# Four buffers for the shared network's rows, and an arena laid out so that gate/up weights of 13 of 32 pairs load inside the loops

### Which function is being tuned?

```python
# layer a: RWKV-like mixing, 4 sequences of 512 tokens, 256 features
h = _layer_norm(x, ln1_g, ln1_b); hh = _time_shift(h)
k, v, r = (mix(h, hh, m) @ W.T for ...)
x = x + jax.nn.sigmoid(r) * wkv(k, v) @ Wo.T
h = _layer_norm(x, ln2_g, ln2_b); hh = _time_shift(h)
x = x + sigmoid(mix(h, hh) @ Wcr.T) * (silu(mix(h, hh) @ Wkey.T) @ Wval.T)
# expert network: 64 experts, top 6 (grouped), capacity 48, width 96
topk_w, topk_ids = _grouped_topk(x @ gate_w, bias)
y = routed(silu(x[e] @ w_gate[e]) * (x[e] @ w_up[e]) @ w_down[e]) weighted, summed by token
shared = _silu(x @ ws_gate) * (x @ ws_up) @ ws_down
x = y + shared
# layer b: retention (q, k, v, g projections, causal decay, rms norm, output projection),
# then the same expert network once more
```

### What does the change do?

The rows of the shared network get four places: two in `slot_out` and two in the `sh_halves` tiles, whose contents have been used by then; one semaphore counts all four stores. In the arena, the last eight pairs' gate/up weights lie where data of the loops lie that is used up earlier (mixed inputs and `dk`, `e2`, `sr` in the first loop; replicas, `y2_next` and `wT` in the second). These loads (8 x 384 KB) are issued inside the closing part of both loops, in the first loop those of the first five pairs too. Down weights are loaded behind `y_raw` as before. The load of the retention weights (`w3`) is cut in four: one part at the start, two inside the first loop's closing part, one behind the shared network's gate/up product.

```diff
@@ -37,11 +37,12 @@
 TURNS = PAIRS // RING
 BEHIND = 3
 FIRST = RING - BEHIND
-LAST_EARLY = FIRST
 WZ = E + 2 * F
 W3 = 3 * KB * HV + HV // P * D + 2 * SUB * 2 * D
 REP = N + P
 TURNED = (SEQS - 1) * KB * T
+WVAL = KB * (5 * D + HID)
+W1 = WVAL + HB * D
 OUTSIDE = 3.0e38
 TAKEN = -3.0e38
 
...
@@ -109,23 +110,23 @@
 
         arena = sb("arena", [P, 22528])
         take = carve(arena)
+        mix = take(3, KB, T)
+        dk = take(KB, T)
+        e2 = take(KB, T)
+        sr = take(KB, T)
         x_all = take(N // P, D)
         xin = take(SUB, D)
         xhat = take(SUB, D)
         hT = take(KB, T + 2)
         dT = take(KB, T)
-        mix = take(3, KB, T)
         cmix = take(2, KB, T)
-        dk = take(KB, T)
-        e2 = take(KB, T)
-        sr = take(KB, T)
         kkT = take(HB, T)
         cr = take(SUB, D)
         take = carve(arena)
         rep = take(4, SUB, D)
         y2_next = take(SUB, D)
+        wT = take(KB, T)
         y2 = take(SUB, D)
-        wT = take(KB, T)
         qkr = take(SUB, 2 * D)
         rot = take(2, 2, 2 * D)
         vtok = take(SUB, HV)
...
@@ -137,12 +138,12 @@
         osq = rot.rearrange("p a b c -> p (a b) c")
         ogT = qkT
         take = carve(arena)
+        wgu_last = take(RING, 2 * KB * 2 * F)
         xg = take(RING, ROW)
         pair_temps = take(2 * KB * P + 4 * F + 2 * P)
         slot_out = take(RING, D)
 
         wgu_first = take(FIRST, 2 * KB * 2 * F)
-        wgu_last = take(RING, 2 * KB * 2 * F)
         wdn_first = take(FIRST, 2 * D)
         wdn_last = take(RING, 2 * D)
         take = carve(pair_temps)
...
@@ -151,7 +152,6 @@
         h2 = take(2, F)
         h2T = take(2, P)
         sh_hT = carve(pair_temps)(2, T)
-        sh_out = slot_out.rearrange("p (b s) d -> p b s d", s=SUB)
         take = carve(arena)
         rep_all = take(SEQS, 4, SUB, D)
 
...
@@ -219,11 +219,10 @@
             xt_done xgT_ready gu_done sg2_ready h2_ready ht_done h2T_slots down_done out_ready
             fin_ready fin_stored gated""".split()
         S = {n: sem(n) for n in names}
-        apart_loaded = [sem(f"apart_loaded{k}") for k in range(RING)]
+        first_loaded = [sem(f"first_loaded{k}") for k in range(FIRST)]
         wt_loaded = [sem(f"wt_loaded{k}") for k in range(RING)]
         gathered = [sem(f"gathered{k}") for k in range(RING)]
         scattered = [sem(f"scattered{k}") for k in range(RING)]
-        sh_stored = [sem(f"sh_stored{k}") for k in range(2)]
         rep_loaded = [sem(f"rep_loaded{r}") for r in range(4)]
         half_loaded = [[sem(f"half_loaded{half}_{r}") for r in range(4)] for half in range(2)]
         fin_loaded = [sem(f"fin_loaded{b}") for b in range(SEQS - 1)]
...
@@ -272,10 +271,11 @@
             return zT[:].rearrange("p k t -> p (k t)")[:, which * SUB * F:(which + 1) * SUB * F]\
                         .rearrange("p (s f) -> p s f", f=F)
 
-        def shared_stored(engine, layer):
-
-            for k in range(2):
-                engine.wait_ge(sh_stored[k], 32 * (layer + 1))
+        def shared_out(b):
+
+            if b < 2:
+                return slot_out[:, b * SUB:(b + 1) * SUB]
+            return sh_halves[:, b - 2].rearrange("p b s f -> p (b s f)")[:, 0:SUB * D].rearrange("p (s d) -> p s d", d=D)
 
         def half_rows(dram, i, base=0):
 
...
@@ -299,9 +299,15 @@
                              (slots_s, slots), (causal_s, causal), (blocks_s, blocks), (gnorm_s, gnorm)):
                 sp.dma_start(dst[:], src).then_inc(S["consts_loaded"], 16)
 
+            def load_gu(pair, wgu, loaded):
+                sp.dma_start(wgu, w_gu[bass.ds(pair, 1)].rearrange("a p n -> p (a n)")).then_inc(loaded, 16)
+
+            def load_down(pair, wdn, loaded):
+                sp.dma_start(wdn, w_down[bass.ds(pair, 1)].rearrange("a p n -> p (a n)")).then_inc(loaded, 16)
+
             def load_pair(pair, wgu, wdn, loaded):
-                sp.dma_start(wgu, w_gu[bass.ds(pair, 1)].rearrange("a p n -> p (a n)")).then_inc(loaded, 16)
-                sp.dma_start(wdn, w_down[bass.ds(pair, 1)].rearrange("a p n -> p (a n)")).then_inc(loaded, 16)
+                load_gu(pair, wgu, loaded)
+                load_down(pair, wdn, loaded)
 
             def load_ring(turn, k):
                 load_pair(turn * RING + k, wgu_ring[:, k, :], wdn_ring[:, k, :], wt_loaded[k])
...
@@ -311,16 +317,16 @@
                 for k in range(RING):
                     load_ring(1 if k < FIRST else 0, k)
 
-            def load_first(layer):
-                sp.wait_ge(S["y_raw"], 2 * SEQS * (layer + 1))
+            def load_first_gu():
                 for k in range(FIRST):
-                    load_pair(k, wgu_first[:, k, :], wdn_first[0:F, k, :], apart_loaded[k])
-
-            def load_last(layer, ks):
-                for k in ks:
-                    if k < FIRST:
-                        sp.wait_ge(apart_loaded[k], 64 * layer + 32)
-                    load_pair((TURNS - 1) * RING + k, wgu_last[:, k, :], wdn_last[0:F, k, :], apart_loaded[k])
+                    load_gu(k, wgu_first[:, k, :], first_loaded[k])
+
+            def load_last_gu():
+                for k in range(RING):
+                    load_gu((TURNS - 1) * RING + k, wgu_last[:, k, :], S["lasts_loaded"])
+
+            def load_w3(lo, hi):
+                sp.dma_start(wregion[:, lo:hi], w3[:, lo:hi]).then_inc(S["w3_loaded"], 16)
 
             def store_base(b, p, layer):
                 sp.wait_ge(S["y_raw"], p * 2 + 2)
...
@@ -348,13 +354,16 @@
             def store_last(layer):
 
                 store_base(SEQS - 1, SEQS * (layer + 1) - 1, layer)
-                load_first(layer)
-                store_rows(SEQS - 1, SEQS * (layer + 1) - 1)
-                load_last(layer, range(LAST_EARLY))
+                if layer:
+                    load_first_gu()
+                for k in range(FIRST):
+                    load_down(k, wdn_first[0:F, k, :], first_loaded[k])
                 if layer == 0:
                     sp.wait_ge(S["sh_gu_done"], SEQS - 1)
-                    sp.dma_start(wregion[:, 0:TURNED], w3[:, 0:TURNED]).then_inc(S["w3_loaded"], 16)
-                load_last(layer, range(LAST_EARLY, RING))
+                    load_w3(0, TURNED)
+                store_rows(SEQS - 1, SEQS * (layer + 1) - 1)
+                for k in range(RING):
+                    load_down((TURNS - 1) * RING + k, wdn_last[0:F, k, :], S["lasts_loaded"])
 
             def stream_pairs(layer):
                 def next_pair(turn, k):
...
@@ -385,12 +394,17 @@
                 sp.dma_start(b[N:, :].rearrange("(n p) d -> p n d", p=P),
                              zero[:, None, :].to_broadcast([P, 2 * REP // P - N // P, D])).then_inc(S["zeroed"], 16)
             fill_ring()
+            load_w3(W1, W3)
             with sp.Fori(0, SEQS - 1) as b:
                 store_prep(b, b, 0)
+            sp.wait_ge(S["o_done"], 2 * SEQS)
+            load_last_gu()
             sp.wait_ge(S["cr_done"], SEQS)
             load_turned(0)
+            load_first_gu()
+            load_w3(TURNED, WVAL)
             sp.wait_ge(S["kv_done"], 2 * SEQS)
-            sp.dma_start(wregion[:, TURNED:], w3[:, TURNED:]).then_inc(S["w3_loaded"], 16)
+            load_w3(WVAL, W1)
             store_last(0)
             stream_pairs(0)
             scatters_over(0)
...
@@ -408,7 +422,9 @@
                 store_prep(b - 1, b + (SEQS - 1), 1)
             store_prep(SEQS - 2, 2 * SEQS - 2, 1)
             sp.wait_ge(S["g_done"], SUB * SEQS)
+            sp.wait_ge(S["y2_ready"], SEQS)
             load_turned(1)
+            load_last_gu()
             store_last(1)
             stream_pairs(1)
             last_loads(sp, (0, 1))
...
@@ -509,7 +525,7 @@
                 for k in range(RING):
                     gather(k)
                 pool.wait_ge(S["yb_stored"], 16 * SEQS * (layer + 1) + 16)
-                shared_stored(pool, layer)
+                pool.wait_ge(S["sh_stored"], 16 * SEQS * (layer + 1))
                 pool.wait_ge(S["zeroed"], 64)
                 turn_step(0, True, False)
                 with pool.Fori(1, TURNS - 1) as turn:
...
@@ -587,12 +603,10 @@
 
             def shared_rows(layer, b):
                 act.wait_ge(S["sh_down_done"], SEQS * layer + b + 1)
-                if b >= 2:
-                    act.wait_ge(sh_stored[b % 2], 32 * layer + 16)
-                act.activation(sh_out[:, b % 2], bank[:, SH_DOWN[b]:SH_DOWN[b] + 2, :].rearrange("p c (s d) -> p (c s) d", d=D),
+                act.activation(shared_out(b), bank[:, SH_DOWN[b]:SH_DOWN[b] + 2, :].rearrange("p c (s d) -> p (c s) d", d=D),
                                ACT.Copy).then_inc(S["sh_out_ready"], 1)
                 act.wait_ge(S["sh_out_ready"], SEQS * layer + b + 1)
-                act.dma_start(seq_rows(acc[layer][1], b), sh_out[:, b % 2]).then_inc(sh_stored[b % 2], 16)
+                act.dma_start(seq_rows(acc[layer][1], b), shared_out(b)).then_inc(S["sh_stored"], 16)
 
```

(13 more changed lines are left out.)

### What does the profiler show before the change?

One profiled execution on the slowest core, in us unless ns is written; L12 is line 12 of the kernel. 1 busy time (PEld: TensorE's weight loads), 2 busy tenths in 40 slices (PEclk: granted clock), 3 DMA queues, 4 the chain that ended last, 5 costly groups with the idle time before them and its releaser, 6 DMA issues.

```text
span 817.6 us, 11023 instructions
## 1 busy us (share of the span) xinstructions
PE 637.2 (78%) x3188; PEld 403.5 (49%) x3188; DVE 477.3 (58%) x1467; ACT 280.4 (34%) x577; POOL 246.6 (30%) x190
## 2 busy tenths in 40 slices
PE   2689989999997297989499999999987567787500
PEld 1346746558586143433147666576565563333200
DVE  5344788787688043334564758878667852333306
ACT  1445164371517142321033254452441524223200
POOL 0102002012011337877032302311210143777720
PEclk9979999999999686677699999999998887779955
DMA  9991100100249928844691004100103593794469
GB/s 309 376 285 33 53 0 32 51 33 0 84 174 313 332 60 222 216 61 55 188 328 37 26 26 134 38 15 33 52 1 110 171 297 114 195 234 63 58 175 366
DMA packets 68077, 109.35 MB, mean 134 GB/s; under 512 B 7336, under 2 KB 46743, under 8 KB 67520
## 3 DMA queue, kind: packets, MB, share of 16 engines
q1 hardware_dynamic: 51104, 88.11, 33.3%
q0 software_dynamic: 11264, 12.31, 10.0%
q10 hardware_dynamic: 5664, 8.39, 2.9%
HBM read 77.35 MB, written 35.65 MB: 138 GB/s over the span
## 4 chain that ended last, share of the span: by engine, by line
PE 37%; DVE 21%; DMA 14%; issue 10%; DVEq 7%; POOL 5%; ACT 4%; POOLq 0%; ACTq 0%; SPq 0%
PE bank L810 10%; PE bank L802 6%; PE bank L991 6%; DMA acc<-arena,dst_ring 6%; DMA acc<-arena 4%; POOL acc L477 3%; PE bank L965 3%; DMA arena<-acc 2%; PE bank L1104 2%; DVE firsts L1274 2%; POOL arena L471 2%; DMA arena<-zrows,src_ring 2%; DVEq L1278 2%; PE bank L954 1%; PE bank L981 1%
## 5 line engine op out<-in xcount | busy, mean ns | idle before, releaser
L1460 DVE SCALAR_TENSOR_TENSOR arena<-arena,bank 64x96 f32<-64x96 f32 x128 | 40.1, 313 | 138.1 <-ACT arena L680 137.1
L810 PE MATMUL bank<-wregion,arena 128*128 128x256 f32 x512 | 115.2, 384 | 2.7 <-DVE arena L1361 2.7
L802 PE MATMUL bank<-arena,wregion 128*128 128x512 f32 x224 | 103.3, 615 | 7.7 <-DVE arena L1180 4.5
L810 PEld LDWEIGHTS bank<-wregion,arena 128*128 128x128 f32 x512 | 97.6, 192 | 19.9 <-DVE arena L1361 3.5
L477 POOL DMA_INDIRECT acc<-arena,dst_ring x64 | 95.4, 1490 | 32.3 <-issue 20.9
L991 PE MATMUL bank<-wregion,arena 128*128 128x512 f32 x192 | 89.5, 612 | 5.4 <-ACT arena L760 2.8
L471 POOL DMA_INDIRECT arena<-zrows,src_ring x64 | 64.4, 1006 | 59.9 <-issue 40.3
L954 PE MATMUL bank<-ident_s,arena 128*128 128x128 f32 x128 | 33.7, 357 | 52.7 <-ACT arena L592 27.5
L802 PEld LDWEIGHTS bank<-arena,wregion 128*128 128x128 f32 x224 | 43.1, 197 | 60.7 <-issue 48.9
L991 PEld LDWEIGHTS bank<-wregion,arena 128*128 128x128 f32 x192 | 35.8, 194 | 47.4 <-issue 38.7
L954 PEld LDWEIGHTS bank<-ident_s,arena 128*128 128x128 f32 x128 | 15.8, 169 | 84.0 <-issue 84.0
(11 more groups left out here) (191 smaller groups left out, 1087.9 us busy)
## 6 DMA issues: line engine op xcount, KB each, us to landing
wgu_ring<-w_gu SPq DMA_DIRECT2D x38, 384.0 KB, 5.0
arena<-w_gu SPq DMA_DIRECT2D x26, 384.0 KB, 8.3
acc<-zero SPq DMA_DIRECT2D x4, 2304.0 KB, 17.0
arena<-acc SPq DMA_DIRECT2D x18, 512.0 KB, 6.8
wdn_ring<-w_down SPq DMA_DIRECT2D x38, 192.0 KB, 6.1
zrows<-zW SPq DMA_DIRECT2D x8, 640.0 KB, 3.7
arena<-w_down SPq DMA_DIRECT2D x26, 192.0 KB, 9.4
acc<-ybuf SPq DMA_DIRECT2D x8, 512.0 KB, 3.0
```

The lines of the kernel that those rows point to most:

```text
L802: last = pe.matmul(bank[:, dst + m, :], w[:, kb, at + m * P:at + (m + 1) * P], src[:, kb, :], start=(kb == 0), stop=(kb == KB - 1))
L810: last = pe.matmul(bank[:, dst + s // 2, (s % 2) * D:(s % 2 + 1) * D], lhs(s, kb), w[:, kb, :], start=(kb == 0), stop=(kb == blocks_in - 1))
L1460: last = dve.scalar_tensor_tensor(out=h2[rows, j % 2, :], in0=sg2[rows, j % 2, :], scalar=w, in1=bank[rows, 2 + j % 2, F:2 * F], op0=ALU.m ...
```

### How fast was the old version?

| what | before |
|---|---|
| median of 3 runs (lowest, highest) | 818.28 us (817.24, 823.02) |
| the profiled execution's own time / its span | 819.39 us / 817.6 us |
| PE, DVE, ACT, POOL busy | 637.2, 477.3, 280.4, 246.6 us |
| mean granted TensorE clock | 0.882 |
| last loop step and first handover to the pairs | about 225 to 288 us |
| second one | about 620 to 681 us |
| gate/up weights of one pair, into the arena | 384 KB, x26, 8.3 us from issue to landing |
| down weights of one pair, into the arena | 192 KB, x26, 9.4 us |
| a shared-network row block to DRAM (ACT's queue) | 512 KB, x8, 9.2 us |
| turned rows, one sequence (`wregion<-zturned`) | 512 KB, x6, 5.3 us |

### What happened to the run time?

Run time went down by 2.4%.

The changed kernel takes 800.68 us in the median of 4 runs (797.51 to 806.01), the kernel before 819.85 us (4 runs, 817.24 to 823.02): ratio 0.9758, 95% interval 0.9726 to 0.9791, so about 19 us or 2.4% faster. The profiled execution took 801.58 us, with a span of 799.6 us (817.6 before).

The account below looks back on a forecast made before the run. It took both handovers to be bound by transfers, with row stores slowed by full queues (314 GB/s, DMA 0.99 busy). Gains of 12 us at the first and 7 us at the second gave 818.3 - 19 = 799 us, range 793 to 807.

Parts of the forecast that it names:

- The time, 799 us in 793 to 807: Whole kernel: both handovers' gains reach the end, 818.3 - 19 = 799 us; faster by over 1% given 0.93.
- Four buffers remove that wait.: Both handovers: third and fourth shared-row blocks no longer wait for a free buffer, behind stores of 19.82 and 12.56 us.
- both parts: Both handovers: four buffers remove the wait; moved gate/up weights take 5.1 and 3.1 MB away, 16 and 10 us at 314 GB/s.
- First handover: PE at 273, VectorE's first product at 279, 12 us gained.: First loop to pairs: PE starts at about 273 instead of 287.6; VectorE's product, after all stores land, at 279 instead of 290.94.
- The landing of the stores: First handover: all four stores land at 278 to 280 us, with 2.1 MB stores and 1 MB gathers and rest weights.
- Second handover: PE 7.4 us earlier, of which 7 us stay.: Second loop to pairs: the same sum puts PE at 673 instead of 680.4 us, of which 7 us stay.
- Both gains should reach the end.: After the handovers: pairs run at GpSimd's and the scatters' unchanged pace, so 818.3 - 19 = 799 us.
- The early loads fit.: Sync queue, free from 221.6: 3.1 MB (10 us) ahead of the turned rows still lets them land before PE's 242.86.

### Why the prediction came out, and which of its steps did not

The main cause of the gain is that 13 and 8 gate/up weight blocks of 384 KB each (5.1 and 3.1 MB) left the handover, the stretch between a loop's last rows and the first expert pair, for one in which the DMA engines had moved only 93 GB/s (first loop) and 119 GB/s (second loop). With these loads moved and two row buffers kept, the kernel took 800.68 us, the same median as the whole change (before: 821.82 us in that comparison); with four buffers and all loads in their old places, it took 825.76 us, 0.5% more than the kernel before.

**The time, 799 us in 793 to 807.** It was 800.68 us. Direction, size and range held, the closeness in part by luck, as two errors of 5 and 6 us cancelled (below).

**"Four buffers remove that wait."** The wait on ScalarE did go, but as a cause of gain this step failed. In the kernel before, ScalarE's copy waited for a store that took 19.8 us, and the chain of waits named exactly this wait. But the buffer was late only because the store was slow, and the store was slow because of what else was in the queues. During those 19.8 us the sync queue moved 4.49 MB, the stores' queue 1.53 MB (queue, packets, MB, share; kernel before, 266.6 to 286.4 us):

```profile
q1 hardware_dynamic: 1424, 4.49, 67.9%
q10 hardware_dynamic: 1535, 1.53, 24.2%
q0 software_dynamic: 384, 0.58, 9.7%
```

The stores were first held up whole and then had the smaller part of the engines. The first store was issued at 264.42 us, and up to 269.4 us its queue moved nothing, while the sync queue moved 1.33 MB (kernel before, 264.4 to 269.4 us):

```profile
q1 hardware_dynamic: 569, 1.33, 105.1%
```

In the same 5 us the changed kernel moved 1.05 MB for the first two stores (the stores' queue):

```profile
q10 hardware_dynamic: 1056, 1.05, 62.0%
```

From 269.4 us on the queues ran side by side; from 276 to 278 us, for example, the sync queue moved 0.37 MB, GpSimd's 0.18 MB and the stores' 0.13 MB. By the Trainium skill (DMA: Bandwidth & Descriptors, Queues, rings and completion order) each DMA engine goes round the queue rows that have work, packet by packet. The trace agrees with that from 269.4 us on; for the 5 us before, it shows one queue alone, and no run here shows why. Without the weights the same stores landed in 3.0 to 4.1 us (the line of the store, changed kernel):

```profile
DMA to landing us min/median/max: 3.0/3.0/4.1
```

and before in 2.9 to 19.8 us:

```profile
DMA to landing us min/median/max: 2.9/9.2/19.8
```

The prediction named both parts and priced only their sum, so this mistake did not show in the time.

**First handover: PE at 273, VectorE's first product at 279, 12 us gained.** PE's start was forecast as two copies of 1.03 us behind the last down product. But the third copy ran beside that product (from 268.87 us), the last one ended at 271.66, and PE's first transposition began at 271.76, 15.9 us earlier than before (287.61) and not 14.5. PE's second transposition then waited for the second gather, which the sum had no term for, and began at 273.73. The landing of the stores was mis-sized: it was forecast for 278 to 280 us, with 2.1 MB of stores and 1 MB of gathers and rest weights under way. From 264.5 to 275.9 us the queues moved the 2.10 MB of stores, but only 0.36 MB of gathers and 0.04 MB of weights, and had slack (DMA share 0.70 from 265 to 274 us). The last store was issued at 271.69 and the product came at 275.93, 15.0 us earlier instead of 12. The first scatter moved by 15.1 us.

**Second handover: PE 7.4 us earlier, of which 7 us stay.** Measured from the loop's last rows, PE began 9.3 us earlier (37.3 us behind them instead of 46.5) and the first scatter came 9.3 us earlier; with the second handover's loads alone moved, and two buffers, the time fell by 10.8 us. The same two terms were mis-sized: the last store was down 3.8 us after its issue, and VectorE's product came 41.2 us after the last rows instead of 49.9.

**"Both gains should reach the end."** Not in full. The two handovers gave 24.4 us in the traces and 18.0 us reached the end of the span. 2.8 us went in the first layer's pairs and the step behind them, and 4.2 us in the second loop; 0.8 us came back in the second layer's pairs. The 1.9 us in the first layer's pairs (92.5 us instead of 90.6) need not belong to the change: with only the second handover's loads moved, those pairs took 92.6 us too. In the second loop, one iteration took 62.1 us instead of 56.2, with TensorE at a lower granted clock (0.76 from 520 to 540 us, 1.00 before). The chain of the changed kernel in that stretch:

```profile
529.31 2.49 PE bank L1117 x16
531.80 1.81 PE bank L1090 x4
```

The kernel before has 1.93 us and 0.93 us for the same groups. The same loads with two buffers, and the same loads with the retention weights late, ran that iteration in 56.2 us at a clock of 1.00. So early loads do not by themselves bring the slow stretch. Whether they make it likelier stays open: it is in 2 of 4 traces of kernels with the first handover's loads early, and in none of 4 with them late. So the total agreed with the forecast by luck in part: two handovers that gained 5 us more than forecast met about 6 us that were lost on the way.

**The early loads fit.** Right. The turned rows, behind 3.1 MB of weights in the same queue, did not hold PE: PE's product that reads them began at 242.90 us (242.86 before), and GpSimd's first gather at 268.07 (268.02).

### What carries over to other kernels?

When the chain of waits names a buffer, look at how long the transfer that frees it takes, and at what it shares the queues with: a 512 KB store that lands in 3 us on free queues and in 20 us in a backlog needs less traffic beside it, not more buffers. Split such a change before believing either half; here one half was the whole gain and the other, by itself, cost 0.5%. Bulk loads belong in stretches where the DMA row is low and the compute row full, even if that takes a new layout of memory to free their place early.

### What did the runs show of the hardware that had not been expected?

Taking away a wait of PE can slow the stage behind it. With four buffers alone PE began two pairs early, stalled for 7.87 us, and then ran them at gate/up products of 1.55 us, where the kernel before reached 0.87 us with the third pair. PEclk was 0.59 from 288 to 306 us against 0.87, and a pair took 3.53 us against GpSimd's 3.10. The same happened in both kernels that had four buffers and a backlog at the first handover, and in neither of the two with two buffers and that backlog. Slow pairs later in a layer did not cost this: in the changed kernel, nine in a row from 687.7 us on left the second layer's scatters at 93.0 us. What lowers the clock at one place and not at another is not shown. By the Trainium skill (TensorE: Matmul & The Clock Gate, Part 1: The HAM clock gate) the clock has just two levels, 1.2 and 2.4 GHz; the 1.55 and 0.87 us of one and the same product fit that.

The slow stretch in the second loop (PEclk 0.76 in the changed kernel, 0.73 from 540 to 560 us with the first handover's loads alone) cost its iteration 5.9 us and the whole loop 4.2 us, and it is in 2 of 8 traces. A single trace is therefore uncertain by that much, about a quarter of the gain that was measured here.
